# Attention units in groups of four, value products alternating between two halves of the output partitions

**Trace summary.** The page is one execution under the profiler, slowest core; times in us unless marked ns, Lnnn a source line. Parts: engine busy times, 40 slices in busy tenths (PEclk is TensorE's granted clock), DMA queues, the critical chain, the costliest instruction groups (busy, mean ns, idle before and its releaser), DMA issues.

```text
span 846.8 us, 12637 instructions
## 1 busy us (share of the span) xinstructions
PE 707.2 (84%) x4067; PEld 436.4 (52%) x4067; DVE 682.8 (81%) x954; ACT 541.4 (64%) x689; POOL 455.7 (54%) x285
## 2 busy tenths in 40 slices
PE   7899987999999997347777677677767799899996
PEld 5555455667676642115545454445534654456653
DVE  7899977455555477999999999999999942799996
ACT  2566605455656456768778687877877610799994
POOL 3888834000000022779999999988899810422221
PEclk9999999799999999658999789888898899899999
DMA  2023003540000021300000000000000002100001
GB/s 51 6 62 63 4 1 62 71 94 2 2 2 2 1 78 41 85 1 0 1 1 1 1 1 0 1 1 0 1 1 0 1 1 37 38 1 0 0 0 25
DMA packets 30036, 15.63 MB, mean 18 GB/s; under 512 B 23983, under 2 KB 25903, under 8 KB 29839
## 3 DMA queue, kind: packets, MB, share of 16 engines
q1 hardware_dynamic: 29694, 14.56, 8.4%
q0 software_dynamic: 288, 0.39, 0.2%
HBM read 5.76 MB, written 0.78 MB: 8 GB/s over the span
## 4 chain that ended last, share of the span: by engine, by line
PE 47%; DVE 35%; issue 7%; POOL 5%; ACT 3%; DMA 1%; SPq 0%; DVEq 0%; POOLq 0%; ACTq 0%
PE ps L547 37%; DVE arena L1328 13%; DVE ps L1005 8%; PE ps L724 5%; POOL arena L1716 4%; DVE arena L1005 4%; DVE arena L1051 3%; PE ps L968 3%; DVE ps L1051 2%; POOL x3t L1716 1%; ACT arena L1675 1%; POOL xn L1716 1%; DVE arena L1271 1%; PE ps L608 1%; DMA arena<-arena 1%
## 5 line engine op out<-in xcount | busy, mean ns | idle before, releaser
L547 PE MATMUL ps<-arena 128*64 128x64 f32 (+4 forms) x1992 | 394.4, 344 | 103.6 <-DVE arena L1328 36.0
L547 PEld LDWEIGHTS ps<-arena 128*64 128x64 f32 (+4 forms) x1992 | 173.9, 140 | 236.0 <-issue 97.3
L1716 POOL TENSOR_TENSOR arena<-arena 128x1024 f32<-128x1024 f32 x81 | 188.3, 2336 | 24.1 <-DVE arena L1328 8.1
L1328 DVE TENSOR_TENSOR_SCAN arena<-arena,ps 128x1024 f32<-128x1024 f32 x66 | 150.9, 2287 | 9.0 <-ACT ps L1662 0.5
L1560 ACT ACTIVATE arena<-arena 128x256 f32<-128x256 f32 x128 | 64.9, 508 | 65.0 <-DVE arena L1210 62.9
L1005 DVE TENSOR_TENSOR ps<-arena,ps 128x1024 f32<-128x1024 f32 x75 | 90.9, 1213 | 6.4 <-PE ps L547 5.5
L1701 ACT ACTIVATE arena<-ps,nycol 128x1024 f32<-128x1024 f32 x64 | 70.5, 1101 | 36.2 <-PE ps L547 36.2
L1662 ACT ACTIVATE arena<-arena,a_col 128x1024 f32<-128x1024 f32 x66 | 75.4, 1143 | 16.3 <-DVE arena L1328 15.7
L1782 POOL MEMSET arena<- 128x6 f32 (+1 forms) x3 | 0.2, 102 | 155.8 <-DVE x2t L1234 155.8
L1835 POOL TENSOR_TENSOR arena<-arena,bmask 128x128 f32<-128x128 f32 x64 | 30.3, 474 | 84.4 <-PE ps L547 75.9
L1328 DVE TENSOR_TENSOR_SCAN arena<-ps,arena 128x1024 f32<-128x1024 f32 x30 | 68.1, 2270 | 2.6 <-POOL arena L1716 2.4
(11 more groups left out here) (196 smaller groups left out, 1176.5 us busy)
## 6 DMA issues: line engine op xcount, KB each, us to landing
arena<-arena SPq DMA_DIRECT2D x66, 64.0 KB
arena<-arena SPq DMA_DIRECT2D x12, 128.0 KB, 3.3
w_conv<-in_c_far SPq DMA_DIRECT2D x1, 1152.0 KB, 5.8
w_conv<-rpb_pad SPq DMA_DIRECT2D x36, 28.0 KB, 1.7
arena<-x SPq DMA_DIRECT2D x12, 64.0 KB, 2.0
arena<-x1t SPq DMA_DIRECT2D x12, 64.0 KB, 2.0
arena<-x3t SPq DMA_DIRECT2D x12, 64.0 KB, 2.0
x<-in_x SPq DMA_DIRECT2D x1, 512.0 KB, 3.2
```

The lines of the kernel that those rows point to most:

```text
L547: return pe.matmul(o, l, r, start=start, stop=stop, **k)
L1328: ve.tensor_tensor_scan(hs_ring[n % RING], decay, add, 0.0, ALU.mult, ALU.add).then_inc(S("scan"), 1)
L1716: return gp.tensor_tensor(o, a, b, ALU.mult)
```

**Timings so far.**

| what | value |
|---|---|
| time, median of 3 runs | 856.31 us (848.66 to 857.09) |
| time of the profiled execution | 848.61 us |
| its span | 846.8 us |
| TensorE busy (PE) | 707.2 us, 84% |
| VectorE busy (DVE) | 682.8 us, 81% |
| ScalarE busy (ACT) | 541.4 us, 64% |
| GpSimd busy (POOL) | 455.7 us, 54% |
| mean granted TensorE clock | 0.917 of full speed |
| score product matmuls, 72x256 bf16, from 150 to 360 us | 238 records, 290 ns mean of one |
| transposes, line 724, from 150 to 360 us | 242 records, 305 ns mean of one |
| value product passes, 128x64 f32, from 150 to 360 us | 992 records, 231 ns mean of one |

**Reference program.**

```python
q = qkv[:, :, :, 0].transpose(0, 3, 1, 2, 4) * scale
kk = qkv[:, :, :, 1].transpose(0, 3, 1, 2, 4)
v = qkv[:, :, :, 2].transpose(0, 3, 1, 2, 4)
...
k_win = kk[:, :, idx_i][:, :, :, :, idx_j]
v_win = v[:, :, idx_i][:, :, :, :, idx_j]
...
attn = jnp.einsum('bnijd,bnipjqd->bnijpq', q, k_win) + bias[None]
attn = jax.nn.softmax(attn.reshape(B_, nh, H_, W_, k * k), axis=-1)
```

**Patch.** Units go through TensorE in groups of four: scores of group g (four units), transposes of group g - 1, value products of group g - 2. Two units share a PSUM bank, the scores have four banks (eight units), the transposed results two. The rings of exponentials and of turned results hold eight units in place of four. Of a pair of turned units VectorE copies the even pair in two copies of 256 columns, ScalarE the odd pair in one of 512. The two query blocks of a pair write their value products to partitions 0 to 63 and 64 to 127, and the loop alternates between them; one image's sums take one bank (128 x 512) in place of two with 64 partitions, two images alternate between banks 4 and 5, and the copies and transposes of the sums follow that shape.

```diff
-        pexp = cv(NSB, SPAN)
-        pt = cv(NSB, SPAN)
+        pexp = cv(NRING, SPAN)
+        pt = cv(NRING, SPAN)
...
-        ot_b = cv(B, T, rows=2 * C)
+        ot_b = cv(B, HALF)
...
-        LAG_TURN, LAG_COPY, LAG_PV = 2, 3, 4
+        GPB = NUNIT // GROUP
+        NGROUP = B * GPB
+        SC_BANKS, PT_BANKS = (0, 1, 6, 7), (2, 3)
...
+            def scores(g):
+
+                b = g // GPB
+                for e in range(GROUP):
+                    q, side = 2 * g + e // 2, SPAN * (e % 2)
+                    if e % 2 == 0 and q >= len(SC_BANKS):
+                        pe.wait_ge(S("neg"), above(2 * (q - len(SC_BANKS)) + 2))
+                    m, i = units[GROUP * (g % GPB) + e]
+                    queries, keys = slice(QB * i, QB * i + QB), slice(C * first_key_row(i), C * first_key_row(i) + SPAN)
+                    for h in range(2):
+                        o = ps[QB * h:QB * h + QB, SC_BANKS[q % len(SC_BANKS)], side:side + SPAN]
+                        if g < OWN // GROUP:
+                            last = mm(o, q_own[:, queries], k_own[h][:, keys])
+                        else:
+                            last = mm(o, q_rows[:, b * NH + 2 * m + h, queries], k_rows[:, b * NH + 2 * m + h, keys])
+                    if e % 2:
+                        last.then_inc(S("sc"), 1)
+
+            def turns(g):
+
+                for e in range(GROUP):
+                    q, side = 2 * g + e // 2, SPAN * (e % 2)
+                    if e % 2 == 0:
+                        pe.wait_ge(S("pexp"), above(GROUP * g + e + 2))
+                        if q >= 2:
+                            pe.wait_ge(S("pt_a" if q % 2 else "pt_v"), above(q // 2))
+                    for c in range(2):
+                        last = pe.transpose(ps[:, PT_BANKS[q % 2], side + P * c:side + P * c + P],
+                                            pexp[:, (GROUP * g + e) % NRING, P * c:P * c + P], ident[:])
+                    if e % 2:
+                        last.then_inc(S("turned"), 1)
+
+            def values(g):
+
+                b = g // GPB
+                if g % GPB == 0:
                     pe.wait_ge(S("vz"), above(b + 1))
-                    pe.wait_ge(S("ot_b"), above(b))
-                pt_done(b, t)
-                half, at = divmod(QB * i, HALF)
-                for c in range(2):
-                    v = V_ROWS.index(first_key_row(i) + 4 * c)
-                    for h in range(2):
-                        last = mm(ps[0:2 * C, 4 + half, at:at + QB], vz[:, v, 2 * m + h].rearrange("p a c -> p (a c)"),
-                                  pt[:, t % NSB, P * c + QB * h:P * c + QB * h + QB],
-                                  start=(m == 0 and at == 0 and c == 0 and h == 0),
-                                  stop=(m == 1 and c == 1 and h == 1), skip_group_check=True)
+                    if b >= 2:
+                        pe.wait_ge(S("ot_b"), above(b - 1))
+                for q in (2 * g, 2 * g + 1):
+                    pe.wait_ge(S("pt_a" if q % 2 else "pt_v"), above(q // 2 + 1))
+                    for c in range(2):
+                        for h in range(2):
+                            for e in range(2):
+                                m, i = units[(2 * q + e) % NUNIT]
+                                at = QB * (i // 2)
+                                v = V_ROWS.index(first_key_row(i) + 4 * c)
+                                last = mm(ps[2 * C * e:2 * C * e + 2 * C, 4 + b % 2, at:at + QB],
+                                          vz[:, v, 2 * m + h].rearrange("p a c -> p (a c)"),
+                                          pt[:, (2 * q + e) % NRING, P * c + QB * h:P * c + QB * h + QB],
+                                          start=(m == 0 and at == 0 and c == 0 and h == 0),
+                                          stop=(m == 1 and c == 1 and h == 1), skip_group_check=True)
                 last.then_inc(S("pv"), 1)
...
+            for g in range(NGROUP + 2):
+                if g == OWN // GROUP:
+                    pe.wait_ge(s_ld["qk0"], QK_LOADS - QK_POOL)
+                    pe.wait_ge(s_ld["qk_pool"], QK_POOL)
+                if g and g < NGROUP and g % GPB == 0:
+                    pe.wait_ge(S("qk_rows"), above(g // GPB))
+                if g < NGROUP:
+                    scores(g)
+                if 1 <= g <= NGROUP:
+                    turns(g - 1)
+                if g >= 2:
+                    values(g - 2)
...
-                for i in range(NBLK):
-                    last = pe.transpose(ps[:, b, 2 * C * i:2 * C * i + 2 * C], ot_b[:, b, P * i:P * i + P], ident[0:2 * C, 0:2 * C])
+                for i in range(NBLK // 2):
+                    last = pe.transpose(ps[:, b, P * i:P * i + P], ot_b[:, b, P * i:P * i + P], ident[:])
...
+            def copy_turned(g, e):
+                q = 2 * g
+                ve.wait_ge(S("turned"), above(q + 1))
+                if g >= 2:
+                    ve.wait_ge(S("pv"), above(g - 1))
+                copied = ve.tensor_copy(pt[:, (GROUP * g + e) % NRING], ps[:, PT_BANKS[0], SPAN * e:SPAN * e + SPAN])
+                if e:
+                    copied.then_inc(S("pt_v"), 1)
...
+                    if e >= 2 and g:
+                        copy_turned(g - 1, e - 2)
                     else:
-                        ve.tensor_copy(small[:, 50 + t % 8:51 + t % 8], ident[:, 0:1])
...
+                        ve.tensor_copy(small[:, 50 + n % 8:51 + n % 8], ident[:, 0:1])
+                    ve.tensor_tensor_reduce(sc[:, n % NSB], ps[:, SC_BANKS[q % len(SC_BANKS)], SPAN * (e % 2):SPAN * (e % 2) + SPAN],
+                                            bias(m, kind_of(i)), 1.0, 4 * BIG, ALU.add, ALU.min,
+                                            nmax[:, n % NSB:n % NSB + 1]).then_inc(S("neg"), 1)
...
+            def copy_turned(g):
+                q, at = 2 * g + 1, (GROUP * g + 2) % NRING
+                ac.wait_ge(S("turned"), above(q + 1))
+                if g >= 2:
+                    ac.wait_ge(S("pv"), above(g - 1))
+                ac.activation(pt[:, at:at + 2].rearrange("p a n -> p (a n)"), ps[:, PT_BANKS[1], :], ACT.Copy).then_inc(S("pt_a"), 1)
...
-                ac.activation(ot_b[:, b, :], bank2(4)[0:2 * C], ACT.Copy).then_inc(S("ot_b"), 1)
+                ac.activation(ot_b[:, b], ps[:, 4 + b % 2, :], ACT.Copy).then_inc(S("ot_b"), 1)
...
+            def attend(g):
+                for e in range(GROUP):
+                    n = GROUP * g + e
+                    ac.wait_ge(S("neg"), above(n + 1))
+                    if n >= NRING:
+                        ac.wait_ge(S("turned"), above((n - NRING) // 2 + 1))
+                    ac.activation(pexp[:, n % NRING], sc[:, n % NSB], ACT.Exp, bias=nmax[:, n % NSB:n % NSB + 1],
+                                  scale=-1.0).then_inc(S("pexp"), 1)
...
+                    if g and e == 1:
+                        copy_turned(g - 1)
```

More of the change, by code:

```diff
@@ L45 @@
 NSB = 4
+GROUP, NRING = 4, 8
 PARTS = 3
@@ L700, in _ @@
             pe.wait_ge(S("v_copied"), 5)
[L702 to L706, removed]
-                for h in range(2):
[L708 to L721, removed]
-                for c in range(2):
-                    last = pe.transpose(ps[:, (2, 3, 7)[t % NUNIT % 3], P * c:P * c + P],
-                                        pexp[:, t % NSB, P * c:P * c + P], ident[:])
-                last.then_inc(S("turned"), 1)
@@ L728, in values @@
-            def values(b, t):
-                m, i = units[t % NUNIT]
-                if t == 0:
-                    pe.wait_ge(S("vz"), above(b + 1))
-                    pe.wait_ge(S("ot_b"), above(b))
-                pt_done(b, t)
-                half, at = divmod(QB * i, HALF)
-                for c in range(2):
-                    v = V_ROWS.index(first_key_row(i) + 4 * c)
-                    for h in range(2):
-                        last = mm(ps[0:2 * C, 4 + half, at:at + QB], vz[:, v, 2 * m + h].rearrange("p a c -> p (a c)"),
-                                  pt[:, t % NSB, P * c + QB * h:P * c + QB * h + QB],
-                                  start=(m == 0 and at == 0 and c == 0 and h == 0),
-                                  stop=(m == 1 and c == 1 and h == 1), skip_group_check=True)
-                last.then_inc(S("pv"), 1)
@@ new lines, in _ @@
+            pe.wait_ge(S("q_part"), 1)
+            pe.wait_ge(S("k_part"), 1)
+            for g in range(NGROUP + 2):
[10 more added lines that the diff above has]
+                    values(g - 2)
@@ L770, in _ @@
+            pe.wait_ge(S("neg"), above(B * NUNIT))
             pe.wait_ge(s_ld["mamba"], MAMBA_LOADS)
@@ L773, in _ @@
             last.then_inc(S("w_step"), 1)
-            pe.wait_ge(S("neg"), above(B * NUNIT))
             for b in range(B):
                 pe.wait_ge(S("ot_b"), above(b + 1))
-                for i in range(NBLK):
```

(51 more changed lines are left out.)

**Predicted.** The prediction took TensorE to bound the attention stage and summed 856 - 14 (changes of kind) - 15 (two halves) + 4 (fill and drain) - 2 (copies and transposes of the sums) = 829 us, range 812 to 850.

**After the run.** The edit saved 6.1% of the run time.

The changed kernel takes 799.71 us (median, 797.53 to 802.94), the kernel before 853.53 us (844.50 to 857.09). The ratio is 0.9386, 95% interval 0.935 to 0.9421: 54 us faster, about twice the forecast gain of 27 us (856 to 829). The profiled execution took 799.51 us, its span is 797.7 us; that of the kernel before is 846.8 us, so the two traces differ by 49.1 us, less than the medians do.

The account below looks back on a forecast made before the run.

Parts of the forecast that it names:

- Both mechanisms: In the attention stage on TensorE: fewer changes of kind, entered at 14 us, and value products in two halves at once, entered at 15.
- TensorE bounds the stage: Attention stage, steady state: TensorE busy 19.98 of 20 us, VectorE 11.31 and ScalarE 11.83; one unit takes 1.09 us.
- A set of changes of kind costs 0.14 us: TensorE borders between scores, transposes and values: 0.14 us lost per unit, three units in four spared, 14 us over 128 units.
- The array works on both halves at once: Even and odd value products in different output column groups run together: 0.44 becomes about 0.25 us a unit, 24 us in all.
- only partly realised: Value products in two halves: held likelier than not, but only 15 of the 24 us were counted.
- undiscounted forecast of 0.19: Value products in two halves: full gain of 0.19 us a unit, 24 us in all, before only 15 were counted.
- The discount of 9 us: Value products in two halves: 24 us worked out, 15 us entered in the sum.
- The fill was put at 4 us: Start of attention, at the 5.59 us DMA wait: about 2.5 us of work held back at low clock; 4 us with the drain.
- 4 - 2 = +2 for fill, drain and copies: Attention stage: 4 us lost to longer fill and drain, 2 us regained by fewer, shorter copies and transposes of the sums.
- The stated way to be slower: Values stay serial and TensorE waits 0.9 us in each of 32 groups for the last softmax pass: about 873 us; slower 0.07.

**Why the prediction was right in direction and wrong in size.**

The prediction said 829 us, 812 to 850, counted from a time before of 856 us. Measured were 799.7 us against 853.5 before, ratio 0.9386 (0.935 to 0.9421). Both mechanisms that it named are real; the two gains in its sum were entered at 29 us and came to 54.

**The main cause.** In the attention stage TensorE was the limit, and four units took 4.35 us of its time (4 x 1.09). Two gains brought that to 2.55 us: eight transposes now stand together in the queue in place of two, and the value products write two halves of the output partitions in place of one. The table has the times of four units at the full clock, read from the starts of the transposes. All its kernels have the other parts of the change, the banks, rings and copies; 4.32 us is the old arrangement among them:

| | values in one half of the partitions | values in two halves |
|---|---|---|
| transposes of one unit at a time (4 runs) | 4.32 us, kernel 848.4 us | 3.62 us (0.19 of it a wait for VectorE) |
| transposes of a pair at a time (2 runs) | not run | 2.84 us |
| transposes of four units at a time (1 run) | 3.47 us, kernel 823.6 us | 2.55 us, kernel 799.7 us |

Both undone, with the banks, rings and copies of the change kept, the kernel took 848.4 us (ratio 0.9949, 0.9914 to 0.9984), and in its trace the attention ends at 298.65 us against 298.68 before: grouping and the two halves are nearly the whole gain. Grouping alone gives 4.32 - 3.47 = 0.85 us a group, the two halves on top of it 0.92; taken the other way round it is 0.89 for the halves and 0.88 for the grouping, the wait of 0.19 left out. Over the 30 groups after the wait for the loads that would be 26 and 28 us. Whole kernels bear this out as far as their noise allows: 848.4 us with neither, 823.6 with grouping alone (ratio 0.9703), 799.7 with both.

**"TensorE bounds the stage" was right.** It still does: busy 20.00 of 20 us from 180 to 200 us. VectorE, 11.31 before, is at 18.67 there. With 31 units in these 20 us that is 0.60 us a unit against TensorE's 0.64, so a further cut of TensorE's work alone could gain only some 0.04 us a unit, an estimate.

**"A set of changes of kind costs 0.14 us" failed; it costs 0.29.** The prediction read from the borders between scores, transposes and values what a unit loses there, and took the grouping to save three quarters of it. This is the first mis-sized term: 14 us were forecast for the grouping, about 26 came.

Each further run of transposes in a group adds the same: 2.55, 2.84, and 3.43 without the wait, for one, two and four runs, 0.29 to 0.30 each; with the values in one half (4.32 - 3.47) / 3 = 0.28. The step that misled was to take the gap from a unit's first to its second transpose, 0.16 us, for the price of a transpose in a long run. It holds part of the entry cost. The starts of the single records of a group show where the 0.29 us lie:

| step | us | the same step inside a run, us | lost |
|---|---|---|---|
| last score product to first transpose | 0.203 | 0.109 | 0.094 |
| first transpose to second | 0.165 | 0.109 | 0.056 |
| last transpose to first value pass | 0.203 | 0.109 | 0.094 |
| first value pass to the next of the same half | 0.107 | 0.058 | 0.049 |

The prediction had the first, half of the third, and neither of the others. From value passes to score products nothing is lost: the step is 0.058 us there too.

The Trainium skill, TensorEngine Tiling (Array Packing), Key Properties, says "Mode switching requires drain", of a change of the way in which the array is split into tiles. The transposes write 128 partitions and the score and value products 64, so this agrees with a fixed price for each run of transposes, 0.29 us here, and none between values and scores; that a drain is what fills it, no run here shows.

**"The array works on both halves at once" was right; counting only part of it failed.** The prediction worked out 24 us for it and entered 15, as "only partly realised"; about 28 came. With all value products in the lower half, still alternating between two banks, the group went from 2.55 to 3.47 us, so the halves are worth 0.92 / 4 = 0.23 us a unit against an undiscounted forecast of 0.19.

The forecast was short even so because it gave the values 0.44 of the 0.52 us between the last transpose and the second score product, and the first score product the rest; but the values filled all of it. The trace of the kernel before already shows the first score product running beside them, and with it that the array does work on two products at once. This is the answer for line 547 between 223.6 and 223.7 us (count, shortest, median and longest time in ns, then the forms):

```profile
L547 PE MATMUL ps<-arena x6: 222/222/297, 223.4 to 223.7; 128*64 128x64 f32 x5, 72*64 72x256 bf16 x1
```

One score product (72x256) is in flight among five value passes. By the starts of the single records it starts at 223.603 us, the value passes around it at 223.597 and 223.655, 0.058 us apart as if it were not there. Its neighbour in the unit starts only behind the values, at 223.77. One of a unit's two score products writes the upper 64 partitions, which the values left free; that it is the one which runs beside them is inferred. The discount of 9 us thus stood against a row that could have been read beforehand.

The same page of the Trainium skill, same section, says that tiles operate independently; the trace agrees, with seven passes of 222 ns in flight where one half alone has four. Which destination changes matters: with two banks of the same half a value pass starts every 0.058 us, as with one bank before. The order matters less than was thought: with the even block's four products before the odd block's, the kernel took 805.6 us and the group 2.93, not the 3.4 of serial products.

**The fill was put at 4 us; the loss came elsewhere.** The prediction expected the longer groups to hold back work at the wait for the loads that rearrange queries and keys, which then has to be done behind it. That cannot be found as a loss of that size. This is an account from the end of that wait (148.8 us in both) to the last write of `x2t`, the result of the attention layer (298.68 and 247.47 us). In it 120 units remain; the low clock is the granted 0.50 into which TensorE falls while it waits:

| item | us |
|---|---|
| 120 units, 1.09 to 0.64 each | -54 |
| three waits for the values of a new image, 2.7 before, none after | -3 |
| shorter tail: from the first product behind the last unit (with `w_dt`, 288.55 and 238.67) to `x2t`, 10.1 to 8.8 | -1 |
| first stretch at the low clock, costs 3.4 before, 2.0 after | -1 |
| new wait for the second image's rows, 165.06 + 1.15 to 170.40 | +4 |
| second stretch at the low clock behind it | +3 |
| sum | -52 |
| measured | -51.2 |

The sixth row is what the steps from 170.40 to 177.56 us took beyond those of a full-clock group. This new wait was not forecast: the rows of the second image are there at 170.4 us, and the kernel before came to them later. Seven of the 59 us gained are given back there. About 1 us is left for fill and drain. All terms but the 120 units together come to about +3 us, where the prediction's sum had 4 - 2 = +2 for fill, drain and copies; as the parts are others, that agreement is luck.

**The stated way to be slower did not occur.** It was a wait of 0.9 us in each group for the last exponential, with values that stay serial; between 178 and 232 us TensorE's weight loads wait 0.7 us in all for ScalarE, in three places.

**What stays open.** With scores and transposes unit by unit and the values in two halves from the start, the clock did not rise from 0.50 in the whole stage and the kernel took 887.2 us. With the same order and the values in one half it was back at 1.00 at 154 us, 5 us after the wait for the loads; and switched to that order at the full clock it stayed at 1.00 (823.6 us). So it took both the low clock at the start and this arrangement. What of it holds the clock was not settled. The half per cent between the kernel before and the one with both parts undone was not located either; in their two traces `x2t` ends within 0.1 us.

**What to carry to other kernels.**

Where TensorE is never idle, read the spacing of starts within a long run of one kind and at its borders: full-width transposes mixed with products of 64 output columns cost 0.29 us for every separate run here, so batch them. Let narrow products that are close in the queue write different halves of the output partitions; here the values then took about half the time, and another bank in the same half did nothing. Look in the trace before for two kinds that already overlap, before discounting such a gain. After such a gain look for the next load that now comes too late, and for the clock behind the wait.

**What the runs showed of the hardware that was not expected.**

- A run of transposes (128 output columns) among products of 64 has a fixed price of 0.28 to 0.30 us, linear from one to four runs a group. It lies in four gaps: before the run, behind its first transpose, behind the run, and behind the first product after it.
- Products of the two halves overlap even in blocks of eight passes: 2.93 us a group, against 2.55 alternating and 3.47 in one half. TensorE does not keep the order of the queue in this: in the kernel before, a score product starts at 223.603 us and two value passes that stand ahead of it in the queue at 223.655 and 223.714.
- TensorE can be busy 20.00 of 20 us and still be granted 0.50 of its clock for the whole stage (the clock was at 0.50 from 143 to 324 us, and TensorE never idle from 150 to 320), while nearly the same stream, switched to at the full clock, keeps 1.00. The two kernels took 887.2 and 823.6 us, a difference larger than the whole gain of the change.
